# ScalarE fetches one edge tile of every sixteen bodies row by row, and the last group of a layer is taken tile by tile

**Profile.** The page is one execution under the profiler, slowest core; times in us unless marked ns, Lnnn a source line. Parts: engine busy times, 40 slices in busy tenths (PEclk is TensorE's granted clock), DMA queues, the critical chain, the costliest instruction groups (busy, mean ns, idle before and its releaser), DMA issues. The chain is left out here.

```text
span 4069.2 us, 249223 instructions
## 1 busy us (share of the span) xinstructions
PE 3390.1 (83%) x91120; PEld 2579.9 (63%) x91121; DVE 2478.6 (61%) x7009; ACT 2570.8 (63%) x10506; POOL 2994.2 (74%) x3223
## 2 busy tenths in 40 slices
PE   8888888888888878888888888888888888888887
PEld 6666666666655655665766666666666666666666
DVE  6555555555554444444567777777677666666667
ACT  6666666666666666666466666666666666666665
POOL 5777777777777777777457777777777777777776
PEclk9999999999999999999999999999999999999999
DMA  5333333333333333333244444444444343333334
GB/s 159 85 86 86 87 86 86 85 86 85 78 76 74 76 75 75 76 75 74 81 134 109 110 108 108 109 109 108 108 110 101 97 99 98 96 99 98 97 99 122
DMA packets 352353, 387.63 MB, mean 95 GB/s; under 512 B 153157, under 2 KB 273961, under 8 KB 351974
## 3 DMA queue, kind: packets, MB, share of 16 engines
q0 software_dynamic: 147744, 252.35, 26.0%
q10 hardware_dynamic: 89600, 70.95, 6.5%
q1 hardware_dynamic: 114728, 61.71, 5.5%
HBM read 357.00 MB, written 23.76 MB: 94 GB/s over the span
## 5 line engine op out<-in xcount | busy, mean ns | idle before, releaser
L643 POOL DMA_INDIRECT e_rows<-scratch_table,k_index x3078 | 2911.3, 946 | 983.9 <-issue 862.4
L670 ACT ACTIVATE e_match<-e_match,e_attr 128x40 f32<-128x40 f32 x9408 | 2138.9, 315 | 30.4 <-issue 29.1
L714 PE MATMUL e_sum<-e_match,e_msg 128*32 128x40 f32 (+1 forms) x81536 | 1539.2, 217 | 546.8 <-DVE e_msg L917 268.5
L714 PEld LDWEIGHTS e_sum<-e_match,e_msg 128*32 128x32 f32 x81536 | 1334.3, 112 | 915.9 <-DVE e_msg L920 320.5
L912 DVE TENSOR_TENSOR e_msg<-e_w,e_rows 128x512 f32<-128x512 f32 x784 | 542.1, 691 | 1435.9 <-DMA e_rows<-scratch_table,k_index 1305.0
L661 ACT ACTIVATE e_hidden<-e_h 100x512 f32<-100x512 f32 (+1 forms) x784 | 384.2, 490 | 1351.7 <-PE e_h L694 1335.1
L707 PEld LDWEIGHTS e_w<-k_fc,e_hidden 100*128 100x128 f32 (+1 forms) x6272 | 806.2, 189 | 348.6 <-issue 331.0
L707 PE MATMUL e_w<-k_fc,e_hidden 100*128 100x192 f32 (+1 forms) x6272 | 1024.2, 365 | 0.8 <-issue 0.6
L694 PE MATMUL e_h<-e_inputs,k_fc 128*100 128x512 f32 (+1 forms) x1568 | 710.0, 535 | 106.1 <-issue 62.2
L917 DVE TENSOR_TENSOR e_msg<-e_w,e_rows 128x384 f32<-128x384 f32 x784 | 429.9, 548 | 0.0
L915 DVE TENSOR_TENSOR e_msg<-e_w,e_rows 128x384 f32<-128x384 f32 x784 | 429.6, 548 | 0.0
(11 more groups left out here) (132 smaller groups left out, 1024.0 us busy)
## 6 DMA issues: line engine op xcount, KB each, us to landing
e_kept_rows<-scratch_table SPq DMA_DIRECT2D x6208, 0.6 KB
e_inputs<-in_inputs ACTq DMA_DIRECT2D x196, 256.0 KB
e_rows<-scratch_table,k_index POOLq DMA_INDIRECT x3078
e_attr<-in_edge_attr ACTq DMA_DIRECT2D x390, 24.0 KB
e_inputs<-in_inputs ACTq DMA_DIRECT2D x196, 40.0 KB
e_xb<-in_xT SPq DMA_DIRECT2D x50, 128.0 KB
scratch_yT<-m_yT SPq DMA_DIRECT2D x10, 640.0 KB, 4.4
e_xb<-scratch_yT SPq DMA_DIRECT2D x50, 128.0 KB
```

What stands on the lines that cost most here:

```text
L643: pool.indirect_dma_start(out=rows[j][:, t, :], out_offset=None, in_=table_dram, in_offset=bass.IndirectOffsetOnAxis(ap=index[k][:, c:c + ...
L670: last = nc.scalar.activation(match[j][:, t, c, :], match[j][:, t, 4, :], ACT.Copy, scale=attr[q][:, e0 + t, e:e + 1])
L714: return nc.tensor.matmul(out[32 * g:32 * g + 32, c0:c0 + n, :], m[:, f:f + 32], m5[:, which:which + n, :], start=first and opens, stop=en ...
```

**Starting point.**

| what | value |
| --- | --- |
| median of three runs | 4072.26 us (4069.91 to 4073.3) |
| profiled execution | 4070.92 us, its span 4069.2 us, mean granted TensorE clock 0.985 |
| busy over the span | PE 83%, DVE 61%, ACT 63%, POOL 74% |
| 500 us in layer 0's edges (500 to 1000) | PE 420.91, DVE 267.46, ACT 327.67, POOL 378.11 us busy |
| 500 us in layer 1's edges (2600 to 3100) | PE 435.29, DVE 357.86, ACT 309.02, POOL 375.06 us busy |

**Computes.**

```python
w   = silu(edge_scalars @ W_fc1) @ W_fc2           # weights of each edge
gs, gv = x1s[edge_src], x1v[edge_src]              # gather of the source rows
mid0a = w0 * gs * e_s
mid0b = w3 * (einsum('euc,ec->eu', gv, e_v) / SQRT3)
mid1a = w1[:, :, None] * gs[:, :, None] * e_v[:, None, :]
mid1b = w2[:, :, None] * gv * e_s[:, :, None]
agg = segment_sum(concat(mid0a, mid0b, mid1a, mid1b), edge_dst) / sqrt(16)
...
x = _layernorm(x + _L0_gnn_ref(x, ...))            # layer 0
x = _layernorm(x + _L1_gnn_ref(x, ...))            # layer 1: five message parts, else alike
```

**Modification.** SyncE's spans become sixteen bodies long with four fetched tiles each (six spans per layer). ScalarE copies the 128 rows of one more tile of each span, eight rows per body, and places them in the last body of the span, in group 2; POOL leaves that gather out. ScalarE's loop runs over spans instead of bodies. The last sixteen bodies of POOL stand outside its loop with constant counts. In the last group of each layer the gathers signal on a semaphore per tile, and DVE's messages and PE's sums go tile by tile. The four `msg_done` semaphores become one that counts by one. The fourth column of a small table is dropped.

```diff
-TAB = 4
+TAB = 3
-FIRST, SPAN = 2, 8
+FIRST, SPAN = 2, 16
-FETCHED, FETCHED_GROUP = (3, 7), 1
+FETCHED, FETCHED_GROUP, ACT_GROUP = (3, 7, 11, 15), 1, 2
...
+FETCHED_TILES = SPANS * len(FETCHED)
...
+def act_tile(span):
+
+    return ((FIRST + span * SPAN + SPAN - 1) * GPB + ACT_GROUP) * TPG + TPG - 1
...
+        act_rows, act_index = sb("act_rows", [P, D]), w["act_index"]
...
-        msg_done = [sem(f"msg_done{j}") for j in range(GPB)]
+        msg_done = sem("msg_done")
+        last_gathered = [gathered[GPB - 1]] + [sem(f"last_gathered{t}") for t in range(1, TPG)]
...
         @block.gpsimd
         def _(pool):
-            def gather(i, position, j):
+            def gather(i, position, j, last=False):
                 k = position % 2
-                started = not isinstance(i, int)
+                started = not isinstance(i, int) or i >= FIRST
                 if started:
                     count, summed = 16 * (i - position % 2), GPB * i + j - GPB + 1
-                    pool.compute_val(count)
-                    pool.compute_val(summed)
-                    pool.wait_ge(prepared, 1)
+                    if not isinstance(i, int):
+                        pool.compute_val(count)
+                        pool.compute_val(summed)
+                        pool.wait_ge(prepared, 1)
                     pool.wait_ge(index_in[k], count)
                     pool.wait_ge(sum_done, summed)
...
-                fetched = started and position in FETCHED and j == FETCHED_GROUP
+                fetched = started and (position in FETCHED and j == FETCHED_GROUP or position == SPAN - 1 and j == ACT_GROUP)
...
-                    ).then_inc(gathered[j], 32 if fetched and t == tiles[-1] else 16)
+                    ).then_inc(last_gathered[t] if last else gathered[j], 32 if fetched and t == tiles[-1] else 16)
...
-            with pool.Fori(0, SPANS) as span:
+            with pool.Fori(0, SPANS - 1) as span:
                 for position in range(SPAN):
                     for j in range(GPB):
                         gather(FIRST + SPAN * span + position, position, j)
+            for position in range(SPAN):
+                for j in range(GPB):
+                    i = BODIES - SPAN + position
+                    gather(i, position, j, (i, j) == (BODIES - 1, GPB - 1))

         @block.scalar
         def _(act):
-            def scale_matches(i, j):
+            def load_act_index(span):
+                act.dma_start(act_index[:, :], d["act_index"][:, bass.ds(span * BATCH, BATCH)]).then_inc(act_index_in, 16)
+
+            def row_numbers(span, batch):
+                if batch == 0:
+                    landed, free = 16 * (span + 1), 16 * (FIRST + SPAN * span)
+                    act.compute_val(landed)
+                    act.compute_val(free)
+                    act.wait_ge(prepared, 1)
+                    act.wait_ge(act_index_in, landed)
+                    act.wait_ge(act_placed, free)
+                _, numbers = nc.values_load_multi_w_load_instructions(
+                    act_index[batch:batch + 1, :], engines=[act.engine], min_val=0, max_val=NPAD - 1,
+                    skip_runtime_bounds_check_because="sources are node numbers")
+                return numbers
+
+            def fetch_rows(batch, numbers, first, last):
+                for r in range(first, last):
+                    p = batch * BATCH + r
+                    act.dma_start(act_rows[p:p + 1, :], table_dram[bass.ds(numbers[r], 1), :]).then_inc(act_row_in, 16)
+
+            def place_rows(span):
+                landed, summed = 16 * P * (span + 1), GPB * (FIRST + SPAN * span + SPAN - 2) + ACT_GROUP + 1
+                act.compute_val(landed)
+                act.compute_val(summed)
+                act.wait_ge(prepared, 1)
+                act.wait_ge(act_row_in, landed)
+                act.wait_ge(sum_done, summed)
+                act.dma_start(rows[ACT_GROUP][:, TPG - 1, :], act_rows[:, :]).then_inc(act_placed, 16)
+
+            def scale_matches(i, j, places=False):
...
+                        if (j, t, c) == (ACT_GROUP, TPG - 1, 0) and not places:
+                            last.then_inc(act_placed, 16)
...
-            for j in range(GPB):
-                scale_matches(0, j)
-            with act.Fori(1, BODIES) as i:
+
+            load_act_index(0)
+            for i in range(FIRST):
                 for j in range(GPB):
                     scale_matches(i, j)
+            with act.Fori(0, SPANS) as span:
+                for position in range(SPAN):
+                    each = BATCH // 2 if position == SPAN - 1 else BATCH // GPB
+                    for j in range(GPB):
+                        places = position == SPAN - 1 and j == ACT_GROUP
+                        scale_matches(FIRST + SPAN * span + position, j, places)
+                        if j == 0:
+                            numbers = row_numbers(span, position)
+                        fetch_rows(position, numbers, min(j * each, BATCH), min(j * each + each, BATCH))
+                        if places:
+                            place_rows(span)
+                load_act_index(span + 1)
...
@@ PE, sum_group
-                pe.wait_ge(msg_done[j], 16 * (i + o // GPB) + 16)
+                pe.wait_ge(msg_done, g + 1)
                 pe.wait_ge(scaled, g + 1)
                 for t in range(TPG):
+                    if t and isinstance(g, int) and g == G - 1:
+                        pe.wait_ge(msg_done, g + t + 1)
                     last = tile_sums(...)
...
@@ DVE, messages
-                dve.wait_ge(gathered[j], GATHERED * i + GATHERED - 16 * EMPTY[j])
+                whole = not (isinstance(g, int) and g == G - 1)
+                dve.wait_ge(gathered[j], GATHERED * i + (GATHERED if whole else 16) - 16 * EMPTY[j])
...
+                if j == ACT_GROUP:
+                    dve.wait_ge(act_placed, 16 * i + 16)
                 dve.wait_ge(w_done, g + 1)
...
+                for t in [slice(0, TPG)] if whole else [slice(t, t + 1) for t in range(TPG)]:
+                    tiles = t.stop - t.start
+                    if t.start:
+                        dve.wait_ge(last_gathered[t.start], 16)
...
+                    nc.vector.tensor_tensor(comps(m[:, t, 128:224]), w_v(128), comps(r[:, t, 64:160]), ALU.mult)
...
+                    last.then_inc(msg_done, 1)
...
-            with dve.Fori(NT, BODIES) as i:
+            with dve.Fori(NT, BODIES - 1) as i:
                 for j in range(GPB):
                     window_at = messages(i, j)
                     add_group(i, j - 1, window_at, matched, GPB * i + j + 1 + AHEAD)
+            for j in range(GPB):
+                window_at = messages(BODIES - 1, j)
+                add_group(BODIES - 1, j - 1, window_at, matched, GPB * (BODIES - 1) + j + 1 + AHEAD)
```

More of the change, by code:

```diff
@@ L60, with fetched_tile @@
 PER_BODY = 4
-FETCHED, FETCHED_GROUP = (3, 7), 1
+FETCHED, FETCHED_GROUP, ACT_GROUP = (3, 7, 11, 15), 1, 2
 PER_TILE = P // BATCH
[L63 to L69, removed]
+assert FIRST + SPAN * SPANS == BODIES and (NT - FIRST) % SPAN == 0 and SPAN == 4 * FETCHED[0] + 4
+assert PER_BODY * SPAN == len(FETCHED) * PER_TILE and SPAN == PER_TILE
+FETCHED_TILES = SPANS * len(FETCHED)
+def fetched_tile(which):
+    return ((FIRST + which * PER_BODY + PER_BODY - 1) * GPB + FETCHED_GROUP) * TPG + TPG - 1
+def act_tile(span):
+    return ((FIRST + span * SPAN + SPAN - 1) * GPB + ACT_GROUP) * TPG + TPG - 1
 C_S, C_X = float(np.sin(np.pi / 8)), float(np.cos(np.pi / 8))
@@ L104, in kept_tensors @@
     w["row_index"] = [ctx.enter_context(nc.sbuf_tensor(f"k_row_index{a}", [PER_TILE, BATCH], I32)) for a in range(2)]
+    w["act_index"] = ctx.enter_context(nc.sbuf_tensor("k_act_index", [PER_TILE, BATCH], I32))
     w["index"] = [ctx.enter_context(nc.sbuf_tensor(f"k_index{k}", [P, STEP], I32)) for k in range(INDEX_BUFFERS)]
@@ L386, in totals @@
                 nc.vector.memset(part_sum[:, 0:1], 0.0).then_inc(grp, 1)
-                nc.vector.memset(entries[:, :, 3], 0)
             def partial(q):
@@ L481, in edge_phase @@
         e_p = ps_misc[:, 64:112].rearrange("p (t c) -> p t c", c=6)
+        act_rows, act_index = sb("act_rows", [P, D]), w["act_index"]
+        act_row_in, act_index_in, act_placed = sem("act_row_in"), sem("act_index_in"), sem("act_placed")
         kept_rows = [sb(f"kept_rows{a}", [P, D]) for a in range(2)]
         row_index = w["row_index"]
-        prepared, zeroed, cleared = sem("prepared"), sem("zeroed"), sem("cleared")
+        prepared, cleared = sem("prepared"), sem("cleared")
+        zeroed, base_part = (sem("zeroed"), sem("base_part")) if L == 0 else (None, None)
+        self_ready, self_out = (sem("self_ready"), sem("self_out")) if L == 1 else (None, None)
         row_index_in, row_in = ([sem(f"{name}{a}") for a in range(2)] for name in ("row_index_in", "row_in"))
@@ L497, in edge_phase @@
```

(77 more changed lines are left out.)

**Forecast.** POOL's gathers, one every 1.25 us, were taken to set the pace in both edge phases. From 4072 us, less 15 us for gathers and 6 us for the tail, plus 1 us for small losses: 4052 us, range 4045 to 4064.

**Effect.** The kernel needs nearly the same time, 0.45% less.

| | before | changed kernel |
| --- | --- | --- |
| median of six runs | 4071.6 us (4069.79 to 4073.77) | 4053.08 us (4051.92 to 4055.35) |
| ratio | | 0.9955, 95% interval 0.9945 to 0.9966 |
| span of the profiled execution | 4069.2 us | 4052.2 us |

A forecast was written before the change was run, and what follows sets the result against it.

The forecast's parts named there:

- 12 gathers at 1.25 us, all on the path: Edge phases: POOL drops 6 gathers per layer, 12 in all, each 1.25 us on the path, saving 15 us.
- POOL's register work and waits are hidden: Between POOL's gather groups: the 0.30 us gap is only issue, so removing this work in the last sixteen bodies gains nothing.
- ScalarE's copies fit under its slack: ScalarE: 8 more row copies per body, some 4 us per 20 us body, fit in about 6 us idle.
- The price of 0.40 us a copy: ScalarE's row copies: each costs 0.40 us, taken from SyncE issuing eight in 3.16 us.
- The tail tile by tile gives 3 us per layer: Last group of each layer: 4.5 us of tail shrinks to about 1.4 us, saving 3 us per layer, 6 us in all.
- The small losses: Whole kernel: an allowance of 1 us added to 4051 us, giving 4052 us.
- The feared way to the other side: ScalarE: 5% of about 610 us of copies surfaces as late Silu or placing, costing 30 us: 4081 us; slower given 0.06.

**Why the prediction was right in its time and wrong in its sum.**

The kernel before took 4071.6 us and the changed one 4053.08 us; forecast were 4052 us, as 15 us from skipped gathers and 6 us from a shorter tail, less 1 us for small losses. The tail is what DVE and PE still do behind the last gather of a layer. The main cause of the gain is the 12 indirect gathers that POOL no longer issues. With everything else of the change kept and these gathers put back the kernel took 4068.74 us, 15.7 us more.

- **12 gathers at 1.25 us, all on the path: right.** POOL issues gathers back to back in both edge phases at 1.25 us, and DVE waited 1,402.5 us for their rows after the change as it had 1,305 us before. Forecast 15 us, measured 15.7 us.
- **POOL's register work and waits are hidden: right.** In the last sixteen bodies, where it is gone, gathers still follow at 1.25 us (1966.13, 1967.38).
- **ScalarE's copies fit under its slack: right.** The price of 0.40 us a copy was right as well: where copies stand close together one follows the other every 0.39 us in the median, of which the issue itself is 0.235 us. It was paid beside the activations, which followed each other every 0.22 us with and without the copies. With POOL's skipping kept and all copies and the placing left out the kernel took 4051.99 us, 1.1 us less, which is within the spread of the runs.
- **The tail tile by tile gives 3 us per layer: wrong, it gives nothing that was measured.** The step that failed is that the next phase follows DVE's last add. It follows the DRAIN instruction that ends POOL's program of the phase, 8.64 us of work that begins when POOL's last gather is done. So the next phase starts 9.9 to 10.0 us after the start of the last gather, whether the last add of layer 0 ends 5.0 us (tile by tile) or 8.0 us (whole group) after it. With the last group taken whole again the kernel took 4052.79 us, against 4053.08 us. Two more gathers behind the last one, awaited by neither DVE nor PE, cost 5.1 us; a wait of POOL for its rows ahead of the drain cost 4.2 us. In layer 1 the tail was also mis-sized: the last add came 7.52 us after the start of the last gather instead of 8.15 us, 0.6 us sooner and not 3. DVE's twenty short products took from 3982.67 to 3986.52 us, and PE summed all four tiles in one piece of 1.94 us from 3986.32 us on, not one by one as their messages came; why it began so late stays open.
- **The small losses: not there as forecast.** The total fits by luck: the 6 us that the tail did not give stand against about 3 us that the medians show without the skipped gathers (4072.1 to 4068.74 us, ratio 0.9991, interval 0.9982 to 1.0001) and the 1 us allowed for. That remainder is not shown to be real, and its cause stays open. The traces suggest one. In the kernel before DVE waited three times, 21.4 us in all, for a tile that SyncE places in layer 1, and longer gather waits followed; in none of the traces with SyncE's sixteen-body spans did it wait for such a tile. The mean granted clock was 0.984 to 0.988 in all 24 later runs of the kernel before, and 0.990 to 0.994 in all 40 runs of the changed kernel and its variants, the one with all gathers put back included. So something in the change besides the skipped gathers went with a higher clock in every run; that it is SyncE's longer spans was not tested.

The feared way to the other side, late Silu or late placing by the copies, did not occur: ScalarE idled 1.83 us before a Silu in the very body that places the tile. The 4081 us put on it are 4051 + 30, without the 1 us for small losses.

The Trainium skill, Perfetto Trace Analysis, section "DMA Instruction — SWDGE (GPSIMD)", says that the profiler ends such a record when the descriptors are generated and not when the data have moved. The trace agrees: the records last 0.95 us and the rows land 2.5 to 2.8 us after issue at the end of layer 1. By that reading the end of the last record tells when POOL's drain can start, and nothing of when DVE can.

**What to carry to other kernels.**

Before a tail is shortened, look at what the first instructions of the next phase wait for in every engine's queue, the drains included: a gap that ends where all engines meet belongs to the engine that arrives there last, and here that was the one that issued the gathers. Where an engine issues back to back, price moved work by the issue interval of that engine, and check that the receiver idles more than the work costs. A total that fits proves none of its terms; put back one part at a time.

**What the runs showed of the hardware that I had not expected.**

- POOL's drain behind its gathers takes 8.64 us (8,643 and 8,642 ns) even when POOL has waited for the last rows first; DVE's takes 17 to 24 ns, SyncE's 7 to 13 ns. When the queue runs ahead, the drain's record begins 7 to 11 us before the last gather and lasts 17 to 21 us, of which only the last 8.6 to 8.8 us follow the end of the last gather's record.
- A row copy issued by ScalarE takes 0.235 us of its queue in the median, and the activations beside it follow each other every 0.22 us as without it. Leaving out all 1,536 copies moved the kernel by 1.1 us, which is not told from nothing.
